# Global attention with three score banks, and its division moved into the next stage

### What does this kernel compute?

```python
def _L0_attn_ref(x, qkv_w, qkv_b, proj_w, proj_b):     # x: 8 x 1024 x 256, H = 16 heads of 16
    qkv = jnp.einsum('bsd,ed->bse', x, qkv_w) + qkv_b
    qkv = qkv.reshape(b, s, 3, H, HD)
    q = jnp.transpose(qkv[:, :, 0], (0, 2, 1, 3))
    k = jnp.transpose(qkv[:, :, 1], (0, 2, 1, 3))
    v = jnp.transpose(qkv[:, :, 2], (0, 2, 1, 3))
    scores = jnp.einsum('bhqe,bhke->bhqk', q, k) * scale
    attn = jax.nn.softmax(scores, axis=-1)
    out = jnp.einsum('bhqk,bhke->bhqe', attn, v)
    out = jnp.transpose(out, (0, 2, 1, 3)).reshape(b, s, d)
    return jnp.einsum('bsd,ed->bse', out, proj_w) + proj_b
...
x = _layernorm(x + _L0_attn_ref(...))      # the stages that the change touches
x = _layernorm(x + _L0_ffn_ref(...))       # two layers of windowed attention and gated feed-forward
x = _layernorm(x + _L1_attn_ref(...))      # a scan over 64 small blocks per sequence
x = _layernorm(x + _L1_ffn_ref(...))
```

### What was edited?

The score banks for columns grow from two to three and are used in rotation; one position of the rotation in each iteration is lent to the turned maxima. The order of TensorE's work in a step becomes column, row, column, value, column, row, column. The value sums are copied by ScalarE instead of VectorE and stored undivided, by feature, with the sums of the exponentials stored apart. TensorE's turning, and VectorE's reciprocal and multiplication, leave this stage. In the closing stage VectorE takes the reciprocal of the 16 x 512 sums of a chunk, TensorE spreads each over its head's 16 feature rows with a product, ScalarE copies that, and GpSimd multiplies; the second turning is gone, and VectorE's additions and moments run one chunk later.

```diff
...
     EXPS = 4 * TURNS
+    READS = EXPS + 1
     HALF = UNITS // 2
     TURN_SHIFT_AT = 11
+    SHIFT_POS = 4 * TURN_SHIFT_AT + 4
     COPY_AT = (1, 9)
...
         return (t + 2, k + 1, p, n - HALF) if not (isinstance(t, int) and t + 2 >= NI) else None
+    def place(m, h):
+        return 4 * m + h + (1 if m > TURN_SHIFT_AT else 0)
+    def reads(t, pos):
+        skipped = 1 if isinstance(t, int) and t == NI - 1 and pos > SHIFT_POS else 0
+        return t * READS + 1 + pos - skipped
+    def reads_before(t, pos):
+        if pos >= 3:
+            return reads(t, pos - 3) + 1
+        if isinstance(t, int) and t == 0:
+            return 1
+        return t * READS + (0, 1, -1)[pos]
...
         row_ps = [st.ps(f"row_ps{i}", [P, 2, CH]) for i in range(2)]
-        col_ps = [st.ps(f"col_ps{i}", [P, CH]) for i in range(2)]
+        col_ps = [st.ps(f"col_ps{i}", [P, CH]) for i in range(3)]
         o_ps = st.ps("o_ps", [P, CH])
-        misc = st.ps("misc", [P, CH])
-        misc_bf = misc[0:SHIFT_ROWS * 4 * KT, 0:P // 2].bitcast(BF16)
+        turned_shift = col_ps[SHIFT_POS % 3][0:SHIFT_ROWS * 4 * KT, 0:P // 2].bitcast(BF16)
...
             def shift_rows(t, k, p):
                 sp.wait_ge(v_mm, t * TURNS + V_CREDIT - TURNS)
-                sp.wait_ge(shift_ev, t + 1)
+                sp.wait_ge(col_read, 1 if isinstance(t, int) and t == 0 else t * READS - READS + SHIFT_POS + 2)
                 for j in range(SHIFT_ROWS):
...
             def store(t, k, qc):
-                sp.wait_ge(normed, t * 2 + qc + 3)
+                sp.wait_ge(o_read, t * 2 + qc + 2)
                 sp.sem_inc(passed, 1)
-                dst = heads_out.rearrange("b g n c -> (b g n) c")[bass.ds(t * L + qc * CH, CH), :]
-                sp.dma_start(dst.rearrange("(a r) c -> r a c", r=P), o_n[qc][:]).then_inc(stored[qc], 16)
+                feats = heads_out.rearrange("b c n -> (b c) n")[bass.ds(t * 4 * EA, 4 * EA), qc * CH:(qc + 1) * CH]
+                for h in range(4):
+                    sp.dma_start(feats[EA * h:EA * (h + 1)], o_sb[qc][32 * h:32 * h + EA]).then_inc(stored[qc], 16)
+                    sp.dma_start(sums_out.rearrange("b h n -> (b h) n")[bass.ds(t * 4 + h, 1), qc * CH:(qc + 1) * CH],
+                                 o_sb[qc][32 * h + EA:32 * h + EA + 1]).then_inc(stored[qc], 16)
             def body(t, k, p):
...
                 if not (isinstance(t, int) and t == 0):
-                    pe.wait_ge(normed, t * 2)
-                pe.transpose(misc_bf, shift[:].rearrange("r j x -> r (j x)"), idb[:]).then_inc(shift_mm, 1)
+                    pe.wait_ge(col_read, t * READS - READS + SHIFT_POS - 1)
+                pe.transpose(turned_shift, shift[:].rearrange("r j x -> r (j x)"), idb[:]).then_inc(shift_mm, 1)
             def col_scores(t, k, p, m, h):
...
                     pe.wait_ge(shift_in[p], k * 48 + 48)
-                pe.wait_ge(exped, t * EXPS + 4 * m + h + 1)
-                pe.matmul(col_ps[h % 2][:], k2[p][0:K2, h, kt * P:(kt + 1) * P],
+                pos = place(m, h)
+                pe.wait_ge(col_read, reads_before(t, pos))
+                pe.matmul(col_ps[pos % 3][:], k2[p][0:K2, h, kt * P:(kt + 1) * P],
                           q2[p][0:K2, h, qc * CH:(qc + 1) * CH], start=True, stop=True).then_inc(col_mm, 1)
...
                     pe.wait_ge(o_read, t * 2 + qc + 1)
-                pe.wait_ge(exped, t * EXPS + 4 * m + 6)
+                pe.wait_ge(col_read, reads(t, place(m, 3)) + 1)
                 for h in range(4):
...
-            def turn_back(t, qc):
-                pe.wait_ge(o_read, t * 2 + qc + 2)
-                pe.wait_ge(normed, t * 2 + qc + 2)
-                if not (isinstance(t, int) and t == NI - 1):
-                    pe.wait_ge(shift_ev, t + 2)
-                for a in range(TPC):
-                    mm = pe.transpose(misc[:, a * P:(a + 1) * P], o_sb[qc][:, a * P:(a + 1) * P], idf[:])
-                mm.then_inc(turned, 1)
             def body(t, k, p):
...
                     col_scores(t, k, p, m, 0)
-                    col_scores(t, k, p, m, 1)
                     ahead = unit(t, k, p, 2 * m)
...
                         row_scores(*ahead)
+                    col_scores(t, k, p, m, 1)
+                    v_step(t, k, p, m)
                     col_scores(t, k, p, m, 2)
-                    v_step(t, k, p, m)
-                    col_scores(t, k, p, m, 3)
                     ahead = unit(t, k, p, 2 * m + 1)
...
                         row_scores(*ahead)
-                    if m == TURN_AT[0] and not first:
-                        turn_back(t - 1, 1)
-                    if m == TURN_AT[1]:
-                        turn_back(t, 0)
+                    col_scores(t, k, p, m, 3)
                     if m == TURN_SHIFT_AT and not last:
...
                     act.wait_ge(shift_in[p], k * 48)
-                act.copy(shift_t[p][:], misc_bf).then_inc(shift_ev, 1)
+                act.copy(shift_t[p][:], turned_shift).then_inc(col_read, 1)
+            def copy_o(t, qc):
+                act.wait_ge(v_mm, t * TURNS + (qc + 1) * KT + V_CREDIT)
+                act.wait_ge(stored[qc], t * 128 + 128)
+                act.copy(o_sb[qc][:], o_ps[:]).then_inc(o_read, 1)
             def exp(t, k, p, m, h):
...
                     act.wait_ge(v_mm, t * TURNS + m - 3 + V_CREDIT)
-                act.activation(probs[m % 4][:, h], col_ps[h % 2][:], ACT.Exp,
-                               scale=float(EA) ** -0.5).then_inc(exped, 1)
+                act.activation(probs[m % 4][:, h], col_ps[place(m, h) % 3][:], ACT.Exp,
+                               scale=float(EA) ** -0.5).then_inc(col_read, 1)
             def body(t, k, p):
...
                         exp(t, k, p, m, h)
+                        if h == 0 and m == COPY_AT[0] and not first:
+                            copy_o(t - 1, 1)
+                        if h == 0 and m == COPY_AT[1]:
+                            copy_o(t, 0)
                     if m == TURN_SHIFT_AT and not last:
...
             pipelined(act, NI, [(body, 1)], peel=2)
+            copy_o(NI - 1, 1)
...
-            def copy_o(t, qc):
-                ve.wait_ge(v_mm, t * TURNS + (qc + 1) * KT + V_CREDIT)
-                ve.wait_ge(turned, t * 2 + qc + 1)
-                ve.tensor_copy(o_sb[qc][:], o_ps[:]).then_inc(o_read, 1)
-            def norm(t, qc):
-                heads = misc[:].rearrange("r (x e) -> r x e", e=2 * EA)
-                ve.wait_ge(turned, t * 2 + qc + 3)
-                ve.reciprocal(recip[qc][:], heads[:, :, EA]).then_inc(recip_done, 1)
-                ve.wait_ge(recip_done, t * 2 + qc + 1)
-                ve.wait_ge(stored[qc], t * 16 + 16)
-                ve.tensor_tensor(o_n[qc][:].rearrange("r a (h e) -> r (a h) e", e=EA), heads[:, :, 0:EA],
-                                 recip[qc][:].rearrange("r (x e) -> r x e", e=1).to_broadcast([P, TPC * 4, EA]),
-                                 ALU.mult).then_inc(normed, 1)
             def body(t, k, p):
...
                 for n in range(UNITS):
-                    if n == 2 * COPY_AT[0] and not first:
-                        copy_o(t - 1, 1)
-                    if n == 2 * COPY_AT[1]:
-                        copy_o(t, 0)
-                    if n == after[0] and not first:
-                        norm(t - 1, 1)
-                    if n == after[1]:
-                        norm(t, 0)
                     if HALF <= n < HALF + 5 and not last:
...
             def load(t, k, p):
-                sp.wait_ge(turned, t * DC + DC)
+                sp.wait_ge(recip_done, t + 1)
+                sp.wait_ge(hT_done, t * DC + DC)
                 sp.sem_inc(passed, 1)
-                for g in range(QUADS):
-                    src = heads[k, g].rearrange("(t a r) c -> t r a c", a=TPC, r=P)[p]
-                    sp.dma_start(h[p][:, :, 4 * EA * g:4 * EA * (g + 1)], src).then_inc(h_in[p], 16)
+                sp.dma_start(total[p][:], sums[k, :, p * CH:(p + 1) * CH]).then_inc(h_in[p], 16)
+                sp.dma_start(h[p][:], heads[k].rearrange("(c r) n -> r c n", r=P)[:, :, p * CH:(p + 1) * CH]
+                             ).then_inc(h_in[p], 16)
                 sp.wait_ge(xb_done, t + 1)
...
             pe.sem_inc(y_mm, 4)
             pe.wait_ge(const_in, 48)
-            def turn(t, k, p):
-                pe.wait_ge(h_in[p], k * 64 + 64)
+            pe.wait_ge(spread_done, 1)
+            def share_out(t, k, p):
+                pe.wait_ge(recip_done, t + 3)
                 for c in range(DC):
-                    pe.wait_ge(hT_done, t * DC + c + 1)
-                    for a in range(TPC):
-                        mm = pe.transpose(turn_ps[p][c][:, a * P:(a + 1) * P], h[p][:, a, c * P:(c + 1) * P], idf[:])
-                    mm.then_inc(turned, 1)
+                    pe.wait_ge(share_done, t * DC + c + 1)
+                    pe.matmul(share_ps[p][c][:], spread[:, 8 * c:8 * c + 8].rearrange("h x e -> h (x e)"),
```

(151 more changed lines are left out.)

### What does the profiler show before the change?

The page is one execution under the profiler, slowest core; times in us unless marked ns, Lnnn a source line. Parts: engine busy times, 40 slices in busy tenths (PEclk is TensorE's granted clock), DMA queues, the critical chain, the costliest instruction groups (busy, mean ns, idle before and its releaser), DMA issues. The chain is left out here.

```text
span 6525.9 us, 122367 instructions
## 1 busy us (share of the span) xinstructions
PE 5904.2 (90%) x34188; PEld 3324.0 (51%) x34188; DVE 4074.9 (62%) x10016; ACT 3042.5 (47%) x6773; POOL 1777.7 (27%) x1746
## 2 busy tenths in 40 slices
PE   8799999999995999998999799999899898888677
PEld 4222222222224566666555466666455465666566
DVE  6777777777744666665222466666333333888787
ACT  2167767676671566665111366666211122222266
POOL 2100000000003566665111366666221100222145
PEclk9799999999997999999999899999899999999888
DMA  7644555555426010001111101000211155233332
GB/s 221 149 74 73 76 78 79 78 77 73 73 42 179 26 31 29 29 29 52 52 48 35 43 29 31 29 29 31 83 55 62 44 183 186 82 83 83 89 96 82
DMA packets 571567, 476.81 MB, mean 73 GB/s; under 512 B 128028, under 2 KB 498512, under 8 KB 569424
## 3 DMA queue, kind: packets, MB, share of 16 engines
q1 hardware_dynamic: 571472, 475.68, 30.7%
HBM read 315.22 MB, written 159.48 MB: 73 GB/s over the span
## 5 line engine op out<-in xcount | busy, mean ns | idle before, releaser
L495 DVE TENSOR_REDUCE co_neg_max<-co_row_ps 128x1 f32<-128x1024 f32 x1024 | 1221.4, 1220 | 355.9 <-PE co_row_ps L374 354.8
L463 ACT ACTIVATE co_probs<-co_col_ps 128x512 f32<-128x512 f32 x2048 | 1162.0, 596 | 511.5 <-PE co_col_ps L390 462.5
L390 PE MATMUL co_col_ps<-co_q,co_k 99*128 99x512 bf16 x2048 | 779.3, 387 | 34.8 <-ACT co_probs L463 10.9
L390 PEld LDWEIGHTS co_col_ps<-co_q,co_k 99*128 99x128 bf16 x2048 | 195.1, 96 | 939.7 <-ACT co_probs L463 884.2
L374 PE MATMUL co_row_ps<-co_k,co_q 96*128 96x512 bf16 x2048 | 633.4, 391 | 32.4 <-DMA co_k<-qk_parts 25.6
L1062 POOL TENSOR_TENSOR wa_probs<-wa_probs,wa_recip 128x512 f32<-128x512 f32 x512 | 521.5, 1040 | 466.3 <-DVE wa_recip L1103 466.3
L1091 DVE CUSTOM_DVE_ANT_0 wa_sim<-wa_s_ps,wa_mask 128x256 f32<-128x256 f32 x1024 | 376.5, 414 | 402.6 <-PE wa_s_ps L922 382.8
L983 ACT ACTIVATE wa_probs<-wa_sim,wa_low 128x256 f32<-128x256 f32 x1024 | 510.9, 501 | 193.0 <-DVE wa_low L1091 193.0
L399 PE MATMUL co_o_ps<-co_probs,co_v 128*32 128x512 f32 x4096 | 545.5, 605 | 33.3 <-DVE co_o_sb L518 32.6
L1336 ACT ACTIVATE gf_ge<-gf_g_ps,gf_bias 128x512 f32<-128x512 f32 x192 | 131.8, 687 | 825.2 <-PE gf_g_ps L1310 825.2
L891 PE MATMUL wa_qk_ps<-wa_w,wa_hT 128*128 128x512 f32 x1024 | 479.0, 611 | 1.0 <-ACT wa_hT L972 1.0
(11 more groups left out here) (217 smaller groups left out, 9928.2 us busy)
## 6 DMA issues: line engine op xcount, KB each, us to landing
co_q<-qk_parts SPq DMA_DIRECT2D x384, 128.0 KB, 5.6
co_k<-qk_parts SPq DMA_DIRECT2D x384, 128.0 KB, 8.2
qk_parts<-pj_split SPq DMA_DIRECT2D x96, 256.0 KB, 2.8
rec<-tp_recs SPq DMA_DIRECT2D x16, 1028.0 KB, 6.9
ts_rc<-rec SPq DMA_DIRECT2D x64, 257.0 KB, 2.7
values<-pj_v SPq DMA_DIRECT2D x64, 256.0 KB, 3.6
co_v<-values SPq DMA_DIRECT2D x32, 512.0 KB, 10.2
wa_xr<-x SPq DMA_DIRECT2D x128, 128.0 KB, 2.0
```

The costliest lines, as they stand in the source:

```text
L390: pe.matmul(col_ps[h % 2][:], k2[p][0:K2, h, kt * P:(kt + 1) * P], q2[p][0:K2, h, qc * CH:(qc + 1) * CH], start=True, stop=True).then_inc( ...
L463: act.activation(probs[m % 4][:, h], col_ps[h % 2][:], ACT.Exp, scale=float(EA) ** -0.5).then_inc(exped, 1)
L495: ve.tensor_reduce(neg_max[p][:, u:u + 1], row_ps[u % 2][:].rearrange("r a n -> r (a n)"), AXX, ALU.max, negate=True).then_inc(maxed, 1)
```

### How long did it take before?

| what | before |
|---|---|
| time, median of 3 runs | 6518.77 us (6518.0 to 6521.96) |
| the profiled execution's own time | 6528.01 us |
| its span | 6525.9 us |
| TensorE busy | 5904.2 us (90%) |
| VectorE busy | 4074.9 us (62%) |
| ScalarE busy | 3042.5 us (47%) |
| GpSimd busy | 1777.7 us (27%) |
| 800 to 1200 us, inside the attention stage: TensorE, VectorE, ScalarE busy | 386.25, 311.46, 280.27 us of 400 |
| granted TensorE clock there | 1.00 |

### What happened to the run time?

The edit cost 1.4% of the run time.

The kernel became slower: 6609.56 us (6607.65 to 6613.34) against 6520.36 us for the kernel before beside it, a ratio of 1.0137 with a 95% interval of 1.0124 to 1.015. The forecast was 6384 us, range 6325 to 6445.

The account below looks back on a forecast made before the run. TensorE was taken to bound the attention stage, though not packed. Per iteration 4.3 + 1.2 - 1.0 = 4.5 us, some 140 us over 31 iterations, with +5 us in the closing stage, gave 6384 us, range 6325 to 6445.

Parts of the forecast that it names:

- 4.5 us in each of 31 iterations: Attention stage: 4.3 us from banks and order plus 1.2 from no turning, less 1.0 for ScalarE's copy; some 140 us.
- about no change, plus or minus 20 us: Closing stage: longer load runs against added GpSimd multiplications and VectorE's longer reciprocal; put at +5 us.
- put at 2 to 3 us: Closing stage: VectorE's reciprocal of 512 elements a lane, on top of its 5 to 6 us in a chunk of 8.5 us.
- 0.27 us was forecast: Attention step: three banks and the new order remove bank waits of 0.21 us and smaller slips; 4.3 us per iteration.
- 1.1 was forecast: Attention stage: TensorE's stall for ScalarE's copy of the value sums, 1.1 us each, two per iteration, against 0.54 before.
- the 1.0 it used: Attention stage: us given back per iteration because ScalarE's copy of the value sums comes later than VectorE's did.
- 1.2 was forecast: Attention stage: us gained per iteration as turning back goes, 240 transposes with 36.1 us busy.
- The case named for a slower kernel: Value product's longer wait eats the bank gain and the reciprocal makes VectorE limit the closing stage: about 6580 us; slower 0.03.

### Why was the forecast wrong?

The change was forecast to gain 134 us, as 4.5 us in each of 31 iterations of the attention stage and 5 us lost in the closing stage. It lost 89 us.

**The main cause is a loop of waits in the closing stage, which became 134.8 us longer; a second cause, of gaps in ScalarE's instructions, cost the attention stage some 94 us.** Both were shown by taking them away alone. With TensorE's projection put ahead of its spreading (the product that gives each head's reciprocal to its 16 feature rows), and nothing else altered, the kernel took 6526.57 us instead of 6609.56. With ScalarE's loop in the attention stage moved on by 56 idle instructions, semaphore increments that nobody waits for, and nothing else altered, it took 6516.92 us. With both it took 6434.17 us, 1.3% faster than the kernel before (6520.34 us beside it).

**The closing stage: "about no change, plus or minus 20 us" was the step that failed.** The forecast had compared each engine's added work with the 8.5 us of a chunk, as if they would overlap. The reciprocal was only a little mis-sized: it was put at 2 to 3 us and measured 3.33. The order of the steps was not looked at. VectorE takes the reciprocal of chunk t and then waits to add the projection of chunk t-1; TensorE does the spreading for t, which needs that reciprocal, and only then the projection of t-1. So 3.33 + 3.7 + 5.9 + 3.9 us stood end to end and made the 17.06 us of a chunk. The stage took 278.0 us instead of 143.2. Turning TensorE's two steps round gave 81 us of it back, with the same work. With the division left out and the old order, the kernel became 54 us faster, more than the 47 us that VectorE saved directly: in a loop each part counts in full. With the order turned, leaving it out gave only 13 us.

After the reordering the stage was still 54 us longer than before the change, with 10.92 us a chunk. VectorE was now the limit, busy 49.27 of 50 us: to its own work came the reciprocal, and its normalisation, which took 1.38 us a chunk in the changed kernel, took 4.43 us in the one shown, beside GpSimd. Close below lay TensorE's new chain of spreading, the wait for the copy and GpSimd's multiplication (2.45 us), and projection, together about 10.5 us where a chunk took about 8.5 before. So leaving out the reciprocal took only some 15 us from the stage. The other 39 or so were not taken apart by a run.

A slower clock had a part in it. In the changed kernel the granted clock was 0.60 to 0.70 in this stage, where it was about 0.8 before; the 256 projection products had 93.4 us of busy time instead of 65.0. With the order turned it was about 0.75, and the spreading took 1.97 us instead of 3.77; the projection products still took 95.6 us.

**The attention stage: the mechanism fits the traces, and the sum came out.** The step went from 3.13 to 2.84 us (0.27 us was forecast, 0.29 measured), and two column products no longer show a wait for a bank (0.59 us for the two, 0.81 before). TensorE's wait for the copy of the value sums grew from 0.54 to 0.86 us; 1.1 was forecast (two such stalls would give back 1.1 us an iteration by the forecast's own figures, not the 1.0 it used). A step with a turning was 0.43 us longer than an ordinary one, so its loss gave 0.9 us an iteration, where 1.2 was forecast. These errors have both signs and partly cancel: with ScalarE's code moved, an iteration took 47.7 us, where it took 52.2 before, and that is the 4.5 us of the forecast. How much of it the third bank gave and how much the new order was not separated by a run. With ScalarE's code moved, the closing stage began 148 us earlier than in the kernel before; 140 was forecast.

**What was missing there is the place of the loop in ScalarE's code; the forecast put it at nothing, without naming it.** The copies of the value sums lengthened the body of the loop from 296 to 308 instructions. In the changed kernel ScalarE then stood idle 88.3 us in 13 gaps, at the first exponential of the loop's body and about 102.7 us apart; the loop makes 14 trips and so jumps back 13 times. In each TensorE waited some 5 us, and in the one looked at closely it then worked for a few us at a granted clock of 0.50. With the body unaltered and moved on by 56 instructions, there was no gap, the granted clock was 1.00 from 400 to 1600 us, and the stage was 94 us shorter. And the kernel before, which had none, got 13 gaps of 94.9 us in all and became 124 us slower when 16 idle instructions were put ahead of its loop. The packets of one instruction queue go with the gaps: 118 and 117 in the two kernels that had them, 52 and 54 in the two that had none. So it is neither the length by itself, nor the copies, nor the loads beside it.

Four placements were seen, counted in ScalarE's instructions from the start of the program: loops from 148 to 444 and from 206 to 514 had no gaps, those from 150 to 458 and from 164 to 460 had them. All four agree with blocks of 256 instructions of which two are at hand, when the second block ends between 444 and 458. The Trainium skill (Runtime: NRT & Kernel Launch, Instruction fetch mechanics) gives just these sizes, and says that a taken branch whose target isn't in the window forces a fetch before execution goes on; the gaps at the loop's head and the added packets of instructions agree with it. Where the blocks begin was not seen, only inferred, nor did a run test the size of 256 by itself.

**The case named for a slower kernel was not the one that came.** It foresaw a VectorE made the limit of the closing stage by a longer reciprocal, and a bank gain eaten up by the value product's wait. The first pointed at the right stage, but at work instead of order; only once the order was turned did VectorE become the limit, and then about half of what it had more to do was a slower normalisation that the forecast didn't have. The second didn't happen.

Together: -148 us in attention by the mechanism, +94 us for the gaps, +81 us for the order in the closing stage, +54 us that this stage still had more after the order was turned, +5 us in the stages behind, which is the +86 us between the two profiled spans.

### What carries over to other kernels?

Where steps of several chunks share engines that work in order, write down for one chunk who waits for whom, and follow the circle over the neighbouring chunk before adding up durations: an engine that takes a new chunk's first step before an old chunk's last one can tie all of them in a row. Look at the order of each engine's queue, not only at its sum.

A loop body of some 300 instructions on ScalarE could be hit by a handful of instructions added anywhere ahead of it: here 16 that do nothing cost 124 us. After a change, look for idle time put down to "issue" at the loop's head, and look at the packets of the instruction queues, before blaming the change itself.

### What did the runs show of the hardware?

A VectorE operation can stand for as long as a GpSimd one. Normalising 256 columns (a subtraction and a multiplication) took 403 to 415 ns in the kernel before, 64 times. With the projection first it came to run beside GpSimd's multiplication and addition, and the four of a chunk took 4.43 us instead of 1.38. In that chunk the first ended 0.15 us behind the end of GpSimd's multiplication and the second, of 2.43 us, 0.15 us behind the end of its addition of 2.39 us; the last two, with GpSimd at a small operation, took 0.4 us each. This was not isolated by a run. The Trainium skill (SBUF — State Buffer, SBUF: two separate sides) describes an exclusive port pair shared by VectorE and GpSimd, held for a whole instruction; these times agree with it.

A gap of ScalarE cost more than itself: 88.3 us of gaps, and 94 us of the stage; in the kernel before with its loop moved, 94.9 us and 111 us. Behind the one shown, TensorE's products ran at half speed for a few us.
